# Four weight layers on one core: batch 1's x moves to GpSimd's queue, and three steps change places

## The chip, the cores and the metric

The kernel runs on one core of a Trainium2 chip. The metric is the device time of one execution in microseconds (us). Its engines work side by side, each through its own list of instructions, and meet at semaphores: TensorE (PE; its weight loads are shown as PEld), VectorE (DVE), ScalarE (ACT), GpSimd (POOL) and SyncE (SP, which here only issues DMAs). SP, ACT and POOL each issue DMAs to a queue of their own.

## The reference, cut to what matters

The input `x` is [4, 512, 256] in float32: four batches of 512 rows. Four layers are added to it one after the other, and each picks or mixes its weights by `cond_8` [4, 8], one row for each batch:

```
x = x + moe(x, cond_8, ...)      # L0: a shared MLP and the top 2 of 8 experts: gelu(x@gate) * (x@up) @ down, 1024 wide
x = x + mlp(x, cond_8, ...)      # L1: the argmax expert: silu(x@Wup + bup) * (x@Wgate + bgate) @ Wdown + bdown, 512 wide
x = x + masked(x, cond_8, ...)   # L2: x @ (sum_g y_g weight_g * mask)^T + bias
x = x + lora(x, cond_8, ...)     # L3: x @ W_base^T + b_base + 2 * sum_e y_e (x @ A_e^T) @ B_e^T
```

## The kernel before, in words

Every float32 product is made of three matmuls on two halves: a value is split into a "hi" part, a rounding written by ACT (or DVE), and a "lo" part, the remainder, written by DVE; PE sums hi*hi, hi*lo and lo*hi. So each weight chunk goes through a chain: SP loads it into `raw`, ACT writes its hi part (`split` in ACT's list, L704), DVE its lo part (`split` in DVE's list, L1030), PE multiplies. DVE counts finished lo parts in the semaphore `split_lo`; `splits_done(b, i)` is the count after chunk i of batch b.

Layer 0 is done in chunks of 128 hidden columns, 18 for batches 0 and 1, 16 for 2 and 3. For chunk i PE computes gate and up into `bank_a` and `bank_b`, ACT applies the gelu (`activate`), DVE multiplies (`hidden`), ACT and DVE split the product (`hidden_hi`, `hidden_lo`), and one chunk later PE multiplies with the down weights (`down`, L1710, L1711 for the hi part, L1714 for the lo part). The order on each engine is written out by hand: `first_head` is batch 0's first 12 chunks, then come six joint units (`pair_unit`) that treat a chunk of batches 0 and 1 together with seven products and three sums, then `second` and so on for the other batches, and `closing` ends the last one. The places in these loops at which a side task runs are constants (`X1_TURN_AT = 3`: DVE turns batch 1's x after chunk 3).

What the change touches:

- SP's loop over `PIECE_ORDER` loads two chunks of weights at a time (`load_piece`) into three slots of `raw`; from the fourth piece on it waits until the slot has been split. After the piece of chunks 6 and 7 it issues `load_x(1)`, four DMAs of 128 KB that scatter batch 1's x as runs of 32 floats into `x_landed[1]`. DVE transposes this (`x_turn_blocks`, L1243), and ACT and DVE split it.
- POOL waits for `split_lo` at `splits_done(0, 3)` and then loads what layer 3 needs: four blocks of the base weight (L617) and eight of `Bs` (L620), eight loads of `y_rows` (L623), `As`, biases and the mask (L626 to L633). DVE reads these from chunk 6 on (`l3_turn_blocks`, L1256; `l3_parts`, L1262 to L1268).
- The first weight chunk's down part is split on DVE alone, in halves, by `first_down_parts(0)` and `first_down_parts(1)` (L1641 and L1643). The second half belongs to chunk 1 and is needed by `l0_down(0, 1)`.
- In joint unit m = 1 DVE transposes a chunk of layer 1's weights (`turn_chunk`, L1061) ahead of the unit's `hidden`.
- At the end PE computes the last product's rows in four tiles of 128 (q = 0 to 3), the hi rows (`high_rows`, L1875 and L1876) and then the lo rows (`low_rows`, L1882); DVE adds the bias to each tile (L1167), and SP (q = 0, 2) and ACT (q = 1, 3) store it.

Of the kernel before, what the change touches and what calls it, by code (L numbers as in the profile page):

```python
# [14 lines left out]
B, S, D = 4, 512, 256  # L15
E = 8
# [172 lines left out]
def build(nc, t):  # L189
    ctx = ExitStack()  # L190
    with ctx:
# [283 lines left out]
        def _(sp):  # L475
            def load_piece(j, gate, up, down):

                slot, (kind, b, c) = raw_slot(j), PIECE_ORDER[j]
                if j >= RAW_SLOTS:
                    kind2, b2, c2 = PIECE_ORDER[j - RAW_SLOTS]  # L480
                    if kind2 == "own":
                        sp.wait_ge(split_lo, splits_done(b2, c2 + 1))
                    else:
                        sp.wait_ge(pair_w_lo, PARTS * (PAIRED[b2] + c2 + 1 - FIRST_JOINT[b2]) + 2)
                m = c if kind == "joint" or (b < JOINT and c < SHARED) else (c - (SHARED if b < JOINT else 0)) % MLP_CHUNKS
                cols = slice(m * P, (m + 2) * P)
                if j == 1:
                    return load_by_chunk(slot, m, gate, up, down)
                for n, w in ((0, gate), (2, up)):
                    sp.dma_start(raw[:, slot, n:n + 2, :],  # L490
                                 w.rearrange("(k p) i -> p k i", p=P)[:, :, cols]).then_inc(raw_in[slot], 16)
                for half_n in range(2):
                    sp.dma_start(raw[:, slot, 4:6, half_n * P:(half_n + 1) * P],
                                 down[(m + half_n) * P:(m + half_n + 1) * P, :]
                                 .rearrange("p (j d) -> p j d", j=KD)).then_inc(raw_in[slot], 16)
# [57 lines left out]
            for j, (kind, b, c) in enumerate(PIECE_ORDER):  # L553
                if j == 0:
                    continue
                own_skill = c - (SHARED if b < JOINT else 0)
                if kind == "own" and own_skill >= 0 and own_skill % MLP_CHUNKS == 0:
                    rows = skill_rows(b, own_skill // MLP_CHUNKS)
                load_piece(j, *(rows if kind == "own" and own_skill >= 0 else shared))
                if (kind, b, c) == ("own", 0, 6):  # L560
                    load_x(1)
                if (kind, b, c) == ("own", 0, 12):
                    first_l1(0)
                if (kind, b, c) == ("joint", 0, 4):
                    first_l1(1)
                if (kind, b, c) == ("own", 0, 14):
                    first_l1(2)
                if (kind, b, c) == ("own", 1, 6):
                    sp.wait_ge(turn_f, 3 * C1)
                    load_x(2)  # L570
                    load_x(3)
                if (kind, b, c) in (("own", 1, 10), ("own", 2, 6), ("own", 3, 2)):
                    later_l1(b)
# [13 lines left out]
        def _(pool):  # L587
# [21 lines left out]
            pool.dma_start(picks[:, :, :].rearrange("p b n -> p (b n)"),  # L609
                           picks_dram.rearrange("(a b) n -> a (b n)", a=1).broadcast_to([P, B * PICK])).then_inc(picks_in, 16)  # L610

            pool.wait_ge(split_lo, splits_done(0, 3))
            base_blocks = t["L3_cond_W_base"].rearrange("(n j) (k q i) -> q j k n i", j=32, q=4, i=32)
            b3_blocks = t["L3_cond_Bs"].rearrange("(q e) (n j) r -> q e j n r", q=4, j=32)
            for q in range(4):
# [3 lines left out]
                for e in range(2):  # L619
                    pool.dma_start(b3_raw[rows].rearrange("j (n e r) -> j n e r", e=2, r=R)[:, :, e, :], b3_blocks[q, e])\  # L620
                        .then_inc(turn_in, 16)
            for e in range(E):
                pool.dma_start(y_rows[e * R:(e + 1) * R, :],  # L623
                               t["cond_8"][:, e:e + 1].rearrange("b e -> e b").broadcast_to([R, B]),
                               allow_slow_non_contiguous=True).then_inc(y_in, 16)
            pool.dma_start(a3, t["L3_cond_As"].rearrange("e r c -> (e r) c")).then_inc(l3_in, 16)  # L626
            row = lambda name: t[name].rearrange("(a n) -> a n", a=1)
# [398 lines left out]
        def _(dve):  # L1026
# [231 lines left out]

            def l3_parts():

                dve.wait_ge(y_in, 16 * E)
                nc.vector.tensor_scalar(y_lora[:, :], y_rows[:, :], LORA_SCALE, None, ALU.mult).then_inc(l3_f, 1)  # L1262
                dve.wait_ge(l3_turn, 2)
                for k in range(KD):
                    block_k = base_t[:, k, k * P:(k + 1) * P]
                    nc.vector.tensor_tensor(block_k, block_k, ident[:, :], ALU.add)
                dve.wait_ge(l3_in, 48)
                nc.vector.tensor_tensor_reduce(out=u3_work, in0=a3, in1=bias2_rows, scale=1.0, scalar=0.0,  # L1268
                                               op0=ALU.mult, op1=ALU.add, accum_out=u3[:, :]).then_inc(u3_done, 1)
# [66 lines left out]
            def first_head():  # L1336
                for i in range(UNIT_AT[0]):
                    if i == SHARED:
                        dve.wait_ge(mine_staged, 1)
                    hidden(0, i, weight=mine[:, skill_of(0, i):skill_of(0, i) + 1] if i >= SHARED else None)  # L1340
                    if i == 0:
                        first_down_parts(0)
                        hidden_lo(0, i)
                        first_down_parts(1)
                    if i + SPLIT_AHEAD <= UNIT_AT[0]:
                        split(0, i + SPLIT_AHEAD)
                    if i:
                        hidden_lo(0, i)
                    if i == MINE_AT:
                        stage_mine(0)  # L1350
                    if i == X1_TURN_AT:
                        x_turn_blocks(1)
                    if i == X1_LO_AT:
                        later_x_lo(1)
                    if i in T_AT:
                        first_combined(T_AT[i])
                    if i == L3_TURN_AT:
                        l3_turn_blocks()
                    if i == L3_OPERAND_AT:
                        l3_parts()  # L1360
                    if i == L3_LO_AT:
                        l3_operand_lo()
                    if i == SUMS_AT[0]:
                        pair_sums(0, 0)
                    if i == MAIN_AT + 1:
                        pair_main_lo(0, 0)
                        c3_sum(0)
                    if i == SUMS_LO_AT[0]:
                        pair_sums_lo(0, 0)
                        weights_split_lo(0, 1, c3_hi, c3_lo, c3[:, :])  # L1370
# [141 lines left out]
            def pair_unit(b, m):  # L1512
# [27 lines left out]
                    split(b + 1, 1)  # L1540
                if m in PAIR_TURN_AT[b]:
                    turn_chunk_lo(b, PAIR_TURN_AT[b][m])
                if m in PAIR_TURN[b]:
                    turn_chunk(b, PAIR_TURN[b][m])
                hidden(b, n, weight=mine[:, 1:2])
                if unit == BIAS_IN:
# [8 lines left out]
                dve.wait_ge(pair_sum, 3 * unit + 3)  # L1555
                nc.vector.scalar_tensor_tensor(low_sum, low_sum, -1.0, first_copy[b], ALU.mult, ALU.mult).then_inc(pair_hid, 1)
                hidden_lo(b, n)

            def pair_head():
                b = JOINT  # L1560
# [122 lines left out]
        def _(pe):  # L1683
# [56 lines left out]
            def l0_gate_up(b, i):  # L1740
                if b == 0 and i == 0:
                    return first_gate_up()
                if b or i >= 2:
                    pe.wait_ge(split_lo, splits_done(b, i))
                else:
                    pe.wait_ge(second_lo, 1)
                gate_up(b, hidden_of(b, i), split_slots(b, i),
                        lambda k: x_hi[:, k, batch_cols(b)], lambda k: x_lo[:, k, batch_cols(b)])

            def l0_down(b, i):  # L1750
                if (b, i) == (0, 0):
                    pe.wait_ge(split_lo, 1)
                if (b, i) == (JOINT, 0):
                    pe.wait_ge(weights_lo, 3 * b)
                down(b, hidden_of(b, i), split_slots(b, i), sums_of(b), i == 0 and b in PAIRED, False)
# [73 lines left out]
            def closing():  # L1829
# [38 lines left out]
                banks = (bank_a[0], bank_b[0], bank_a[1], bank_b[1])  # L1868
                rows = lambda q: slice(q * P, (q + 1) * P)

                def high_rows(k, h):
                    cols = slice(k * D, (k + 1) * D)
                    pe.wait_ge(end_hi, 2 * k + h + 1)
                    for q in (2 * h, 2 * h + 1):
                        nc.tensor.matmul(banks[q][:, 0:D], xs_last_hi[:, k, rows(q)], ca_last_hi[:, cols], start=k == 0, stop=False)  # L1875
                        nc.tensor.matmul(banks[q][:, 0:D], xs_last_hi[:, k, rows(q)], ca_last_lo[:, cols], start=False, stop=False)  # L1876

                def low_rows(h):
                    pe.wait_ge(end_lo, KD * (h + 1))
                    for q in (2 * h, 2 * h + 1):  # L1880
                        for k in range(KD):
                            ins = nc.tensor.matmul(banks[q][:, 0:D], xs_last_lo[:, k, rows(q)], ca_last_hi[:, k * D:(k + 1) * D],  # L1882
                                                   start=False, stop=k == KD - 1)
                        ins.then_inc(end_rows, 1)
# [2 lines left out]
                high_rows(0, 1)  # L1887
                high_rows(1, 0)
                low_rows(0)
                high_rows(1, 1)  # L1890
                low_rows(1)

            def turn_first_x(k):

# [224 lines left out]
```

## Time and profile before

| | |
|---|---|
| time, median of 3 runs | 479.8 us (479.42 to 480.0) |
| profiled execution | 479.69 us, of which its span 478.0 us |
| PE busy | 474.0 us (99% of the span) |
| DVE busy | 394.8 us (83%) |
| ACT busy | 275.7 us (58%) |
| POOL busy | 36.4 us (8%) |
| granted TensorE clock | 0.999 of full speed |
| moved by DMA | 47.35 MB, 99 GB/s on the mean |

The span runs from the first instruction to the last end in the profile; the time of the execution is 1.69 us longer. Busy shares are means over the whole span. A matmul of 512 columns is shown with about 0.39 us, but the next one starts sooner; for PE's pace the starts of neighbours are read, not the durations.

### The profile page before, as it was taken

The numbers are of one execution on the slowest core, as the hardware profiler recorded it, in microseconds if no ns is written. First come the engines' busy times: TensorE is split into PE (matmuls) and PEld (weight loads), VectorE is DVE, ScalarE is ACT, GpSimd is POOL, SyncE is SP. The second block draws the span as 40 slices with busy tenths as digits, with TensorE's granted clock in tenths as the row PEclk, the third lists the DMA queues.
The fourth block names the chain that finished last, engine by engine and source line by source line (L and its number), as shares of the span: only waits on it lengthen the run. The fifth ranks groups of instructions, "written<-read, shape, count | busy, mean of one in ns | idle before, by whom it ended". The sixth has DMA issues, their size and how long they took to land.

```text
span 478.0 us, 6828 instructions
## 1 busy us (share of the span) xinstructions
PE 474.0 (99%) x2167; PEld 395.2 (83%) x2167; DVE 394.8 (83%) x688; ACT 275.7 (58%) x453; POOL 36.4 (8%) x63
## 2 busy tenths in 40 slices
PE   8999999999999999999999999999999999999997
PEld 8788887888888888888888888888888888888886
DVE  6699889888987897889978889898887799965465
ACT  5667586665554563465647566676665365545332
POOL 2753200000100000200000020000001000000000
PEclk9999999999999999999999999999999999999999
DMA  6979981313286362424480043404068224000002
GB/s 190 208 232 263 153 167 48 125 45 89 69 162 146 52 149 88 110 72 128 101 164 0 2 136 108 132 1 132 1 132 199 69 66 133 1 1 1 0 1 88
DMA packets 112971, 47.35 MB, mean 99 GB/s; under 512 B 66504, under 2 KB 111704, under 8 KB 112936
## 3 DMA queue, kind: packets, MB, share of 16 engines
q1 hardware_dynamic: 109328, 41.11, 35.0%
q0 software_dynamic: 2624, 5.23, 4.6%
q10 hardware_dynamic: 984, 0.59, 0.4%
q8 instruction: 17, 0.28, 0.3%
q14 instruction: 18, 0.15, 0.1%
HBM read 44.81 MB, written 2.10 MB: 98 GB/s over the span
## 4 chain that ended last, share of the span: by engine, by line
PE 99%; DVE 0%; DVEq 0%; issue 0%
PE bank_a L1686 8%; PE bank_a L1687 8%; PE bank_a L1688 8%; PE bank_b L1686 8%; PE bank_b L1687 8%; PE bank_b L1688 8%; PE out L1714 4%; PE out L1710 4%; PE out L1711 4%; PE tail L1711 4%; PE tail L1710 4%; PE tail L1714 4%; PE bank_a L1944 3%; PE bank_a L1943 3%; PE bank_a L1945 3%; PE out L1688 2%
## 5 line engine op out<-in xcount | busy, mean ns | idle before, releaser
L725 ACT ACTIVATE hid_hi<-hid 128x512 fp32r<-128x512 f32 x84 | 53.1, 632 | 80.4 <-DVE hid L1041 47.7
L1049 DVE TENSOR_TENSOR hid_lo<-hid,hid_hi 128x512 fp32r<-128x512 f32 x84 | 57.7, 687 | 17.3 <-ACT hid_hi L725 17.2
L717 ACT ACTIVATE hid<-bank_a 128x512 f32<-128x512 f32 x68 | 40.4, 594 | 40.4 <-PE bank_a L1688 38.8
L1041 DVE SCALAR_TENSOR_TENSOR hid<-bank_b,mine,hid 128x512 f32<-128x512 f32 x64 | 47.5, 742 | 19.5 <-PE bank_b L1688 18.4
L1030 DVE TENSOR_TENSOR res_lo<-raw,res_hi 128x768 fp32r<-128x768 f32 x36 | 34.2, 950 | 0.8 <-ACT res_hi L704 0.8
L704 ACT ACTIVATE res_hi<-raw 128x768 fp32r<-128x768 f32 x36 | 30.2, 838 | 0.2
L1686 PE MATMUL bank_a<-x_hi,res_hi 128*128 128x512 f32 x74 | 28.8, 389 | 0.0
L1687 PE MATMUL bank_a<-x_lo,res_hi 128*128 128x512 f32 x74 | 28.8, 389 | 0.0
L1688 PE MATMUL bank_a<-x_hi,res_lo 128*128 128x512 f32 x74 | 28.8, 389 | 0.0
L1030 DVE TENSOR_TENSOR w_lo<-raw,w_hi 128x768 fp32r<-128x768 f32 x30 | 28.5, 949 | 0.0
L1686 PE MATMUL bank_b<-x_hi,res_hi 128*128 128x512 f32 x73 | 28.4, 389 | 0.0
L1687 PE MATMUL bank_b<-x_lo,res_hi 128*128 128x512 f32 x73 | 28.4, 389 | 0.0
L1688 PE MATMUL bank_b<-x_hi,res_lo 128*128 128x512 f32 x73 | 28.4, 389 | 0.0
L704 ACT ACTIVATE w_hi<-raw 128x768 fp32r<-128x768 f32 x30 | 25.1, 838 | 0.0
L1686 PE MATMUL bank_a<-x_hi,w_hi 128*128 128x512 f32 x60 | 23.5, 392 | 0.0
L1687 PE MATMUL bank_a<-x_lo,w_hi 128*128 128x512 f32 x60 | 23.4, 390 | 0.0
L1688 PE MATMUL bank_a<-x_hi,w_lo 128*128 128x512 f32 x60 | 23.3, 389 | 0.0
L1686 PE MATMUL bank_b<-x_hi,w_hi 128*128 128x512 f32 x60 | 23.3, 389 | 0.0
L1687 PE MATMUL bank_b<-x_lo,w_hi 128*128 128x512 f32 x60 | 23.3, 389 | 0.0
L1688 PE MATMUL bank_b<-x_hi,w_lo 128*128 128x512 f32 x60 | 23.3, 389 | 0.0
L857 ACT ACTIVATE c<-bank_a 128x512 f32<-128x512 f32 x14 | 8.4, 599 | 24.2 <-PE bank_a L1945 24.2
L1944 PE MATMUL bank_a<-x_lo,w_hi 128*128 128x512 f32 x56 | 21.8, 389 | 0.0
(355 smaller groups left out, 1323.2 us busy)
## 6 DMA issues: line engine op xcount, KB each, us to landing
raw<-in_L_cond_skill_down SPq DMA_DIRECT2D x64, 128.0 KB, 3.3
raw<-in_L_cond_skill_gate SPq DMA_DIRECT2D x31, 256.0 KB, 3.0
raw<-in_L_cond_skill_up SPq DMA_DIRECT2D x31, 256.0 KB, 3.3
raw<-in_L_cond_shared_gate SPq DMA_DIRECT2D x8, 256.0 KB, 3.5
raw<-in_L_cond_shared_up SPq DMA_DIRECT2D x8, 256.0 KB, 3.4
raw<-in_L_cond_shared_down SPq DMA_DIRECT2D x16, 128.0 KB, 3.5
early<-in_L_cond_weight POOLq DMA_DIRECT2D x2, 1024.0 KB, 7.3
raw_gate<-in_L_cond_W_gate SPq DMA_DIRECT2D x16, 128.0 KB, 3.2
```

The costliest lines, as they stand in the source:

```text
L704: nc.scalar.activation(split_slots(b, i)[0], own_raw(b, i), ACT.Copy).then_inc(split_hi, 1)
L717: nc.scalar.activation(hid[:, tile_of(g)], bank_a[tile_of(g)][:, :], func, **kw).then_inc(act_ready, 1)
L725: nc.scalar.activation(hid_hi[:, tile_of(g)], hid[:, tile_of(g)], ACT.Copy).then_inc(hid_hi_ready, 1)
L1030: nc.vector.tensor_tensor(lo, own_raw(b, i), hi.bitcast(F32), ALU.subtract).then_inc(split_lo, 1)
L1041: ins = nc.vector.scalar_tensor_tensor(tile, bank, weight, tile, ALU.mult, ALU.mult)
L1049: nc.vector.tensor_tensor(hid_lo[:, tile], hid[:, tile], hid_hi[:, tile].bitcast(F32), ALU.subtract).then_inc(hid_lo_ready, 1)
L1686: nc.tensor.matmul(out, w_hi_, v_hi, start=start, stop=False)
L1687: nc.tensor.matmul(out, w_hi_, v_lo, start=False, stop=False)
L1688: return nc.tensor.matmul(out, w_lo_, v_hi, start=False, stop=stop)
L1710: nc.tensor.matmul(banks[:, j, :], hi[:, 4 + j], hid_hi[:, tile], start=start, stop=False)
L1711: nc.tensor.matmul(banks[:, j, :], lo[:, 4 + j], hid_hi[:, tile], start=False, stop=False)
L1714: ins = nc.tensor.matmul(banks[:, j, :], hi[:, 4 + j], hid_lo[:, tile], start=False, stop=stop)
```

## The change

`load_x(1)` leaves SP's list. POOL issues the same four DMAs, ahead of layer 3's loads, and begins them after `splits_done(0, 2)`, which by the new order is the end of `first_down_parts(1)`. The eight loads of `y_rows`, one for each expert, become four, one for each batch. On DVE `split(0, 2)` goes ahead of `first_down_parts(1)`, and PE's and SP's waits follow the new order of the count: PE's chunk 2 waits for the second count, its `l0_down(0, 1)` for the third, and SP's fourth piece for the third in place of the second. In joint unit 1 `turn_chunk` moves behind the unit's `hidden_lo`. At the end PE does tile 2's hi and lo rows before tile 3's.

```diff
@@ SP
-                        sp.wait_ge(split_lo, splits_done(b2, c2 + 1))
+                        sp.wait_ge(split_lo, splits_done(b2, c2 + 1) + (j == RAW_SLOTS))
...
-                if (kind, b, c) == ("own", 0, 6):
-                    load_x(1)
@@ POOL
-            pool.wait_ge(split_lo, splits_done(0, 3))
+            pool.wait_ge(split_lo, splits_done(0, 2))
+            x_blocks = t["x"][1].rearrange("(n j) (k q i) -> q j k n i", j=32, q=4, i=32)
+            for q in range(4):
+                pool.dma_start(x_landed[1][32 * q:32 * (q + 1)].rearrange("j (k n i) -> j k n i", k=KD, i=32),
+                               x_blocks[q]).then_inc(x_in[1], 16)
...
-            for e in range(E):
-                pool.dma_start(y_rows[e * R:(e + 1) * R, :],
-                               t["cond_8"][:, e:e + 1].rearrange("b e -> e b").broadcast_to([R, B]),
+            for b in range(B):
+                pool.dma_start(y_rows[:, b:b + 1], t["cond_8"][b].unsqueeze(1).broadcast_to([E, R]),
                                allow_slow_non_contiguous=True).then_inc(y_in, 16)
@@ DVE
-                dve.wait_ge(y_in, 16 * E)
+                dve.wait_ge(y_in, 16 * B)
...
                         first_down_parts(0)
                         hidden_lo(0, i)
-                        first_down_parts(1)
                     if i + SPLIT_AHEAD <= UNIT_AT[0]:
                         split(0, i + SPLIT_AHEAD)
+                    if i == 0:
+                        first_down_parts(1)
...
-                if m in PAIR_TURN[b]:
+                if m in PAIR_TURN[b] and unit != 1:
                     turn_chunk(b, PAIR_TURN[b][m])
                 hidden(b, n, weight=mine[:, 1:2])
...
                 hidden_lo(b, n)
+                if unit == 1:
+                    turn_chunk(b, PAIR_TURN[b][m])
@@ PE
-                if b or i >= 2:
+                if (b, i) == (0, 2):
+                    pe.wait_ge(split_lo, splits_done(0, 1))
+                elif b or i >= 2:
                     pe.wait_ge(split_lo, splits_done(b, i))
...
+                if (b, i) == (0, 1):
+                    pe.wait_ge(split_lo, splits_done(0, 2))
...
-                def high_rows(k, h):
+                def high_rows(k, h, tiles=None):
...
-                    for q in (2 * h, 2 * h + 1):
+                    for q in tiles or (2 * h, 2 * h + 1):
...
-                def low_rows(h):
+                def low_rows(h, tiles=None):
...
-                high_rows(1, 1)
-                low_rows(1)
+                for q in (2, 3):
+                    high_rows(1, 1, (q,))
+                    low_rows(1, (q,))
```

## Rows read from the trace of the kernel before

**Rows 1.** The page's chain that ended last, shares by engine.
```profile
PE 99%; DVE 0%; DVEq 0%; issue 0%
```

**Rows 2.** Timeline of PE at the head: start, duration, instruction, idle before it.
```profile
12.88 0.61 PE L1714 MATMUL out<-hid_lo,res_hi 128*128 128x512 f32 x2
...
13.53 0.19 PEld L1686 LDWEIGHTS bank_a<-x_hi,w_hi 128*128 128x128 f32 x1 [0.46 <-DVE w_lo L1030]
...
13.86 0.40 PE L1687 MATMUL bank_a<-x_lo,w_hi 128*128 128x512 f32 x1
```

**Rows 3.** Timeline of ACT and DVE in the same stretch.
```profile
11.23 0.85 ACT L704 ACTIVATE w_hi<-raw 128x768 fp32r<-128x768 f32 x1
...
11.86 0.29 DVE L1641 CAST res_hi<-raw 128x256 fp32r<-128x256 f32 x1
...
12.52 0.95 DVE L1030 TENSOR_TENSOR w_lo<-raw,w_hi 128x768 fp32r<-128x768 f32 x1
```

**Rows 4.** Timeline of PE where joint unit 1 ends.
```profile
77.66 0.39 PE L1711 MATMUL out<-hid_hi,res_lo 128*128 128x512 f32 x1
...
77.97 0.30 PEld L1714 LDWEIGHTS out<-hid_lo,res_hi 128*128 128x128 f32 x2 [0.35 <-DVE hid_lo L1049]
...
78.54 0.39 PE L1943 MATMUL bank_a<-x_hi,w_hi 128*128 128x512 f32 x1
```

**Rows 5.** Timeline of DVE in joint unit 1.
```profile
73.79 0.44 DVE L1061 STREAM_TRANSPOSE out_sb<-raw_up 128x256 f32<-128x256 f32 x1
...
74.81 0.71 DVE L1041 SCALAR_TENSOR_TENSOR hid<-bank_b,mine,hid 128x512 f32<-128x512 f32 x1
...
78.11 0.69 DVE L1518 TENSOR_TENSOR hid<-bank_b,hid 128x512 f32<-128x512 f32 x1 [0.19 <-ACT hid L821]
```

**Rows 6.** Timeline of POOL: issuing of DMAs, with their count.
```profile
15.23 0.70 POOL L617 DMA_DIRECT2D raw_gate<-in_L_cond_W_base  x1 [3.80 <-DVE w_lo L1030]
...
22.44 4.13 POOL L623 DMA_DIRECT2D y_rows<-in_cond  x8
...
28.31 0.79 POOL L631 DMA_DIRECT2D bias<-in_L_cond_bias  x1
...
47.85 1.78 POOL L659 DMA_DIRECT2D bias_all<-in_L_cond_Bs  x2
```

**Rows 7.** DMA issues by line: count, KB each, median us from issue to landing.
```profile
early<-in_L_cond_weight POOLq DMA_DIRECT2D x2, 1024.0 KB, 7.3
...
bias_all<-in_L_cond_Bs POOLq DMA_DIRECT2D x2, 64.0 KB, 4.8
```

**Rows 8.** Timelines of SP, DVE, ACT and PE around batch 1's x.
```profile
15.17 4.87 SPq L528 DMA_DIRECT2D early<-in_x  x4
...
24.37 1.25 DVE L1243 STREAM_TRANSPOSE xs<-early 128x1024 f32<-128x1024 f32 x1 [1.43 <-DMA early<-in_x]
...
26.28 0.63 ACT L725 ACTIVATE hid_hi<-hid 128x512 fp32r<-128x512 f32 x1 [1.57 <-DVE hid L1041]
...
28.62 0.39 PE L1710 MATMUL out<-hid_hi,res_hi 128*128 128x512 f32 x1
...
29.52 0.62 PE L1714 MATMUL out<-hid_lo,res_hi 128*128 128x512 f32 x2
...
36.78 0.42 DVE L1268 CUSTOM_DVE_ANT_0 raw_down<-raw_down 128x256 f32<-128x256 f32 x1
```

**Rows 9.** Timeline of DVE and PE at the end.
```profile
473.60 0.75 DVE L1215 TENSOR_TENSOR w_lo<-early,w_hi 128x256 fp32r<-128x256 f32 x2
...
474.38 0.28 PE L1875 MATMUL bank_b<-w_hi 128*128 128x256 f32 x1
...
474.62 0.40 PE L1882 MATMUL bank_a<-w_hi,w_lo 128*128 128x256 f32 x2
...
475.06 0.42 DVE L1167 TENSOR_TENSOR early<-bank_a,bias_all 128x256 f32<-128x256 f32 x1
475.41 0.41 DVE L1167 TENSOR_TENSOR early<-bank_b,bias_all 128x256 f32<-128x256 f32 x1
```

More of the change, by code:

```diff
@@ L1869, in closing @@
                 rows = lambda q: slice(q * P, (q + 1) * P)
-                def high_rows(k, h):
+                def high_rows(k, h, tiles=None):
                     cols = slice(k * D, (k + 1) * D)
                     pe.wait_ge(end_hi, 2 * k + h + 1)
-                    for q in (2 * h, 2 * h + 1):
+                    for q in tiles or (2 * h, 2 * h + 1):
                         nc.tensor.matmul(banks[q][:, 0:D], xs_last_hi[:, k, rows(q)], ca_last_hi[:, cols], start=k == 0, stop=False)
                         nc.tensor.matmul(banks[q][:, 0:D], xs_last_hi[:, k, rows(q)], ca_last_lo[:, cols], start=False, stop=False)
-                def low_rows(h):
+                def low_rows(h, tiles=None):
                     pe.wait_ge(end_lo, KD * (h + 1))
-                    for q in (2 * h, 2 * h + 1):
+                    for q in tiles or (2 * h, 2 * h + 1):
                         for k in range(KD):
```

## The prediction

> **What bounds the kernel now.** I read the page's chain first: TensorE makes up 99% of it and no other engine a whole per cent [rows 1]. So there is no long wait to remove, and a change is worth only the time in which PE stands still, plus what follows its last matmul. The shares of busy time do not show that: a matmul that waits for its weights is drawn longer. I therefore took PE's timeline and read the distance between the starts of neighbouring 512-column matmuls. The undisturbed step is (29.52 - 28.62) / 4 = 0.225 us [rows 8]; elsewhere it is 0.225 to 0.23. Through the whole span I looked for steps over that. Between 13 us and the closing products two places stand out, and the change touches both.
>
> At the head, three matmuls start at 12.88 (two of them) and 13.53, and the next at 13.86 [rows 2]: 0.98 us where three steps are 0.68, so 0.30 us is lost. The wait there ends with DVE's `w_lo`, chunk 2's lo part. In joint unit 1, three steps from 77.66 to 78.54 take 0.88 instead of 0.68 [rows 4]: 0.20 us lost, to DVE's `hid_lo`. DVE's and ACT's timelines show what made these late, POOL's and SP's what the loads cost, and the timeline of the last stores what the third order can do.
>
> **The head: `split(0, 2)` before `first_down_parts(1)`.** ACT's hi part of chunk 2 is done at 11.23 + 0.85 = 12.08, but DVE works from 11.86 to about 12.52 on the first chunk's second half before it starts the lo part, which ends at 12.52 + 0.95 = 13.47 [rows 3]. PE asked for it at 12.88 + 2 x 0.225 = 13.33. In the new order DVE waits for ACT until 12.1 and ends the lo part at about 13.07. That is 0.26 before 13.33; the weight load starts one step ahead of its matmul, at about 13.1, so it just fits. Gain: 0.30 us, at least 0.2 if the weight load still waits a little. What is late next: the second half's parts end at about 13.07 + 0.66 = 13.73 and all that DVE does behind them moves back by some 0.2 us (12.1 minus 11.86). If PE felt all of this one chunk later, 0.1 would be left; PE's timeline shows no step over 0.23 in the next chunks, so I count nothing. SP's fourth piece now starts at 13.8 instead of behind the second count; the 4.87 us of the x loads that followed it on SP are gone [rows 8], so from there on SP is early.
>
> **Joint unit 1: `turn_chunk` behind `hidden_lo`.** The three transposes stand ahead of `hidden` from 73.79 to 74.81, 1.02 us [rows 5], and the whole row of sums and products up to `hid_lo` comes after them in DVE's order. Without them `hid_lo` could be done up to 1.0 us before its 77.91, so at about 77.0, against 77.89 at which PE asks (77.66 + 0.23) [rows 4]. Gain 0.20 us, at the least nothing. The transposes then run from about 76.9 to 77.9, and the next sum, which began at 78.11 behind a copy of ACT [rows 5], still begins no later. Their reader, the hi part of the turned chunk, stands in the next unit's list. No cover is lost.
>
> **The end: tile 2's lo rows before tile 3's hi rows.** Today PE starts tile 2's lo rows at 474.62 and DVE ends the two last tiles one after the other from 475.06 and 475.41 [rows 9]. In the new order tile 2's lo rows would start where tile 3's hi rows start now, at 474.38. But their weights are DVE's last `w_lo`, which ends at 473.60 + 0.75 = 474.35. How long PE needs behind such an end is seen at the head: `w_lo` ends at 13.47, and the matmul after the first one starts at 13.86, so the first effectively at 13.63, 0.16 behind [rows 2, 3]. By this the lo rows start at 474.51, 0.13 late, and tile 3 behind them is 0.13 late too. Tile 2's sum gains; tile 3's lo rows, at 474.62 + 0.24 = 474.86 before, end 0.13 later, and DVE, which used to start tile 3 at 475.41 because it was still busy with tile 2, starts it at 474.86 + 0.40 + 0.13 + 0.04 = 475.43. So the step that sets the end moves by +0.02: I count nothing, with bounds from a gain of 0.11 (no stall) to a loss of 0.1.
>
> **The loads.** x on POOL: the trace has no such load there. The nearest row by the number of short runs is L659: it writes 128 x 8 = 1024 runs of 16 floats, as x's 32 x 32 = 1024 runs of 32 floats for each quarter, at 1.78 / 2 = 0.89 us of issuing each [rows 6], and lands 4.8 us after issue; the far bound is the 1 MB load with 7.3 [rows 7]. POOL waits for a lo part of DVE, and before it began at 15.23 [rows 6]; now it waits for 13.73. For the start I allow 0.3, twice the 0.16 that PE takes at the head, so 14.05; four issues end at 17.6, the last of them lands at 16.7 + 4.8 = 21.5, or 24.0 by the far bound. Before, DVE stood idle 1.43 us until x came at 24.37 [rows 8]. So x comes earlier by 0.4 to 2.9 us. For the time this is worth nothing: that idle time never reached PE. From x to PE runs the transpose, `hidden` and its hi part, which ended at 26.28 + 0.63 = 26.91, and PE read it at 28.62, 1.7 us later [rows 8]. The cover is this 1.7, less the 0.16 of a start and the 0.3 by which PE now comes sooner: x costs something only if it lands after about 25.6.
>
> Layer 3's twelve blocks took from 15.23 to 22.44 [rows 6], 7.2 us. They now run from 17.6 to 24.8. The eight loads of y took 4.13, 0.5 each; four take 2.1 (at most 0.9 each, 3.6). All behind them moves by 26.9 - 26.5 = +0.4 us, at most +1.9. The last of those DVE needs was issued at 28.31 and is used at 36.78 [rows 6, 8]; with 7.3 us to landing [rows 7] it lands at 36.0, or 37.5 with both far bounds, where its usual landing would be about 34. SP's later pieces start up to 4 us earlier, but no piece shows as late now, so nothing is gained there either.
>
> **A rule that speaks against it.** POOL's issues beside DVE's work take 0.70 and 0.5 to 0.9 in this trace [rows 6], while DVE was at work on lo parts and transposes. The Trainium skill, SBUF — State Buffer, sections "SBUF: two separate sides" and "Who interferes with whom", says that GpSimd writes the descriptors of its DMAs itself and is shut out while DVE runs an instruction in a two-port mode, such as a float32 copy; its example goes from about 620 to about 3100 ns. By that figure four loads would be an estimated 12.4 us instead of 3.6, and x some 2.6 us too late. The same page says that an operation on two SBUF tensors only takes the read side, which descriptor writing does not need; the rows here agree.
>
> **Sum.** 0.30 + 0.20 + 0 + 0 = 0.50 us, bounds 0.1 to 0.6 from these edits. Against the profiled execution 479.69 - 0.50 = 479.2; against the median of the runs, 479.8 - 0.5 = 479.3 us. That is 0.1%. About 0.2% (0.96 us) is what a measurement of this kernel can tell from no change; the three runs before differ by 0.58 us.
>
> **Rivals.**
> - *The stalls change place.* DVE's delay of 0.2 behind `split(0, 2)` reaches PE, and the turned chunk's 1.0 us pushes DVE's sum of unit 2. For: DVE is busy 83% of the time. Against: it waits for PE or ACT in both stretches. Gain about 0.1 at the head, none in the unit: 479.7.
> - *Slower: POOL's issuing is held up beside DVE, and x comes late.* The point from which it decides is a landing at 25.6, so a last issue that starts after 20.8 with 4.8 us to land: over 2.25 us for each issue. Each us beyond that is a us of PE. At three times the row, 2.7 us, the last one starts at 14.05 + 8.0 = 22.1 and lands between 26.9 and 29.4 (with 4.8 or 7.3), 1.3 to 3.8 late; the middle, less the 0.5 gained, is 481.8. Against it: no POOL issue in the rows takes over 0.9, though DVE was at work beside them. (This is what the page's rule would do here.)
> - *More than the stalls.* The steps that are slightly long around both stalls and the last stores gain as well, by 0.4 to 0.6 more: 478.8. Nothing in the rows promises it.
>
> **Chances.** The sum as worked out 0.70, stalls that change place 0.14, x or layer 3 late 0.07, more than the stalls 0.09. Only the last, and little of the first, passes 0.96 us: faster 0.12. The slow side is the late x and a little noise: 0.08. Same: 0.80. The range takes the sum's bounds (479.2 to 479.7) and half of the spread of the runs on both sides, 0.3, and on the low side the third rival: 478.7 to 480.0. The likeliest time is 479.3.
>
> **What would show it.** Right: at about 13 us three steps of 0.23 behind the last `L1714`, with `w_lo` ahead of the second half's parts; at 77 us no wait for `hid_lo`; x on POOL with four issues of about 0.9 and no idle time of DVE ahead of its transpose; a short wait of PE ahead of tile 2's lo rows and DVE's last sum at the same distance from the end. Wrong: a wait of PE near 28 us or 37 us, POOL issues of several us, or a new step over 0.3 us anywhere between.

## The result, and the profile after

The changed kernel takes 479.09 us (median of 14 runs, 478.72 to 479.42); the kernel before, beside it on the same chip, 479.69 us (14 runs). The ratio is 0.9985 with a 95% interval of 0.9978 to 0.9992: 0.15% faster, which is less than the 0.2% that the prediction named as the measure's limit, on the side that it forecast. It had 479.3 us, and "same" as the likeliest outcome, at 0.80. The profiled execution took 478.82 us, its span 477.1 us.

The head after, on PE and then on DVE, answers to [rows 2, 3]:

```profile
12.48 0.62 PE L1718 MATMUL out<-hid_lo,res_hi 128*128 128x512 f32 x2
12.93 0.39 PE L1690 MATMUL bank_a<-x_hi,w_hi 128*128 128x512 f32 x1
13.16 0.39 PE L1691 MATMUL bank_a<-x_lo,w_hi 128*128 128x512 f32 x1
```
```profile
11.63 0.96 DVE L1031 TENSOR_TENSOR w_lo<-raw,w_hi 128x768 fp32r<-128x768 f32 x1
12.51 0.29 DVE L1645 CAST res_hi<-raw 128x256 fp32r<-128x256 f32 x1
```

Three steps from 12.48 to 13.16 take 0.68 us where they took 0.98: the wait is gone whole, 0.30 us. The lo part now ends at 12.59, and the first matmul behind PE's wait for it (L1690) starts 0.34 later, on the beat. That matmul does not read the lo part yet: PE waits ahead of all matmuls of the chunk, and the lo part is read by the third, L1692. By the rows of before, a wait in that place could have saved the 0.30 us too, since the third matmul is due some 0.3 us after the lo part's end (13.33 + 0.45 against 13.47); this was not tried.

Joint unit 1, PE and DVE, answers to [rows 4, 5]:

```profile
76.91 0.39 PE L1715 MATMUL out<-hid_hi,res_lo 128*128 128x512 f32 x1
77.14 0.62 PE L1718 MATMUL out<-hid_lo,res_hi 128*128 128x512 f32 x2
77.59 0.39 PE L1952 MATMUL bank_a<-x_hi,w_hi 128*128 128x512 f32 x1
```
```profile
73.07 0.75 DVE L1042 SCALAR_TENSOR_TENSOR hid<-bank_b,mine,hid 128x512 f32<-128x512 f32 x1
...
75.53 0.69 DVE L1050 TENSOR_TENSOR hid_lo<-hid,hid_hi 128x512 fp32r<-128x512 f32 x1
76.13 0.44 DVE L1062 STREAM_TRANSPOSE out_sb<-raw_up 128x256 f32<-128x256 f32 x1
```

Three steps take 0.68 instead of 0.88. `hid_lo` ends at 76.22, 0.92 before PE uses it, and the transposes follow it.

The loads, POOL's issues, then DVE's transpose of x and its use of layer 3's last load, answer to [rows 6, 8]:

```profile
13.55 3.27 POOL L613 DMA_DIRECT2D early<-in_x  x4 [2.55 <-DVE res_lo L1647]
16.72 0.77 POOL L619 DMA_DIRECT2D raw_gate<-in_L_cond_W_base  x1
...
23.90 2.61 POOL L625 DMA_DIRECT2D y_rows<-in_cond  x4
26.29 0.80 POOL L627 DMA_DIRECT2D raw_down<-in_L_cond_As  x1
...
28.14 0.94 POOL L632 DMA_DIRECT2D bias<-in_L_cond_bias  x1
```
```profile
23.27 1.25 DVE L1244 STREAM_TRANSPOSE xs<-early 128x1024 f32<-128x1024 f32 x1 [1.05 <-DMA early<-in_x]
...
35.87 0.42 DVE L1269 CUSTOM_DVE_ANT_0 raw_down<-raw_down 128x256 f32<-128x256 f32 x1
```

x is there at 23.27, and DVE still waits 1.05 us for it, 0.4 us less than before. Layer 3's last load that DVE waits for was issued at 28.14, landed 4.8 us later, at 32.9, and is used at 35.87. The end, on PE and DVE, answers to [rows 9]:

```profile
473.52 0.51 PE L1890 MATMUL bank_a<-w_hi,w_lo 128*128 128x256 f32 x2
473.86 0.29 PE L1883 MATMUL bank_b<-w_hi 128*128 128x256 f32 x1
```
```profile
474.06 0.42 DVE L1168 TENSOR_TENSOR early<-bank_a,bias_all 128x256 f32<-128x256 f32 x1
474.53 0.42 DVE L1168 TENSOR_TENSOR early<-bank_b,bias_all 128x256 f32<-128x256 f32 x1
```

Two 256-column steps (0.24 us undisturbed) take 0.34 at 473.52: a new wait of about 0.1 us, ahead of tile 2's lo rows. From 13 us to there no step of PE is longer than the one of 0.31 at 260.34, which stands in the kernel before as well (0.32 at 261.30).

The spans differ by 0.9 us, more than the sum of 0.5. The first row of each fence shows why, PE's first matmul of 512 columns, before and after:

```profile
6.41 0.47 PE L1730 MATMUL bank_a<-x_hi,res_hi 128*128 128x512 f32 x1
```
```profile
6.01 0.48 PE L1734 MATMUL bank_a<-x_hi,res_hi 128*128 128x512 f32 x1
```

In the profiles of this study it starts anywhere from 6.01 to 6.61, once at 7.01. Ahead of it PE waits for the first load of x where the trace names a reason (0.64 us in e1, 0.29 in e10). None of the edits stands ahead of it, and kernels with x on SP (6.03 to 6.53) and on POOL (6.01 to 6.61, and the 7.01) start in the same range. So I used a second measure, free of that start: the **distance** from this matmul's start to the start of DVE's last sum. It is 475.41 - 6.41 = 469.00 before and 474.53 - 6.01 = 468.52 after: 0.48 us, the 0.50 of the two waits less 0.02.

### The profile page after: what moved, and what is told of

The parts are those of the page before. It is cut to its first block, busy times and chain, and to the rows that moved or that the text cites. A ratio compares the mean times of both kernels' runs of the same rounds, so it can differ in the third digit from the quotient of the medians.

```text
span 477.1 us, 6825 instructions
## 1 busy us (share of the span) xinstructions
PE 473.3 (99%) x2167; PEld 394.9 (83%) x2167; DVE 395.0 (83%) x688; ACT 275.7 (58%) x453; POOL 38.0 (8%) x63
## 4 chain that ended last, share of the span: by engine, by line
PE 99%; DVE 0%; issue 0%
PE bank_a L1690 8%; PE bank_a L1691 8%; PE bank_a L1692 8%; PE bank_b L1691 8%; PE bank_b L1692 8%; PE bank_b L1690 8%; PE out L1714 4%; PE out L1715 4%; PE out L1718 4%; PE tail L1715 4%; PE tail L1718 4%; PE tail L1714 4%; PE bank_a L1952 3%; PE bank_a L1953 3%; PE bank_a L1954 3%; PE out L1691 2%
## 5 line engine op out<-in xcount | busy, mean ns | idle before, releaser
L1690 PE MATMUL bank_a<-x_hi,res_hi 128*128 128x512 f32 x74 | 28.8, 389 | 0.0
L1692 PE MATMUL bank_a<-x_hi,res_lo 128*128 128x512 f32 x74 | 28.8, 389 | 0.0
L1692 PE MATMUL bank_b<-x_hi,res_lo 128*128 128x512 f32 x73 | 28.4, 389 | 0.0
L1690 PE MATMUL bank_b<-x_hi,res_hi 128*128 128x512 f32 x73 | 28.4, 389 | 0.0
L1690 PE MATMUL bank_a<-x_hi,w_hi 128*128 128x512 f32 x60 | 23.4, 390 | 0.0
L1691 PE MATMUL bank_a<-x_lo,w_hi 128*128 128x512 f32 x60 | 23.4, 390 | 0.0
L1692 PE MATMUL bank_a<-x_hi,w_lo 128*128 128x512 f32 x60 | 23.4, 389 | 0.0
L1690 PE MATMUL bank_b<-x_hi,w_hi 128*128 128x512 f32 x60 | 23.3, 389 | 0.0
L1692 PE MATMUL bank_b<-x_hi,w_lo 128*128 128x512 f32 x60 | 23.3, 389 | 0.0
L1952 PE MATMUL bank_a<-x_hi,w_hi 128*128 128x512 f32 x56 | 21.8, 390 | 0.0
```

The lines of the kernel that those rows point to most:

```text
L1690: nc.tensor.matmul(out, w_hi_, v_hi, start=start, stop=False)
L1691: nc.tensor.matmul(out, w_hi_, v_lo, start=False, stop=False)
L1692: return nc.tensor.matmul(out, w_lo_, v_hi, start=False, stop=stop)
```

## The experiments

Medians and ratios are against the kernel before, run beside each one on the same chip. The distance is read from each one's single profile.

| run | time, us | before, us | ratio, 95% interval | distance, us |
|---|---|---|---|---|
| e1_head | 479.33 | 479.67 | 0.9990 (0.9976 to 1.0004) | 468.70 |
| e2_unit | 479.34 | 479.67 | 0.9992 (0.9984 to 1.0001) | 468.80 |
| e3_end | 479.67 | 479.67 | 1.0003 (0.9993 to 1.0014) | 469.19 |
| e4_loads | 479.74 | 479.67 | 0.9997 (0.9988 to 1.0006) | 469.12 |
| e5_x_behind_half | 481.08 | 479.79 | 1.0028 (1.0016 to 1.0041) | 470.71 |
| e6_x_behind_all | 486.01 | 479.79 | 1.0120 (1.0098 to 1.0143) | 475.44 |
| e7_end_sum_later | 479.58 | 479.79 | 0.9997 (0.9986 to 1.0008) | 468.33 |
| e8_copies | 479.15 (one run) | 479.79 | | 468.51 |
| e9_after_again | 479.10 | 479.67 | 0.9989 (0.9980 to 0.9998) | 468.68 |
| e10_store_split | 479.54 | 479.67 | 0.9999 (0.9991 to 1.0008) | 469.94 |
| e11_late_before | 480.89 | 479.67 | 1.0031 (1.0021 to 1.0040) | 470.22 |
| e12_late_after | 479.21 | 479.67 | 0.9989 (0.9980 to 0.9998) | 468.52 |

The intervals of the four parts alone (e1 to e4) all include 1, so the times cannot tell them apart; the distances and PE's steps do. The four differences of the medians, -0.34, -0.33, 0.00 and +0.07 us, add up to the -0.60 of the whole.

### The four parts alone

**e1_head**: the kernel before with the head's order alone.

```diff
-                        first_down_parts(1)
                     if i + SPLIT_AHEAD <= UNIT_AT[0]:
                         split(0, i + SPLIT_AHEAD)
+                    if i == 0:
+                        first_down_parts(1)
```

> Only the order at the head: chunk 2's lo part ahead of the first chunk's second half, with the waits of PE and SP that belong to it. Theory (two waits of PE make the gain): three matmul steps behind the first lo down products go from 0.98 to 0.68 us, and the distance from PE's first 512-column matmul to DVE's last sum, 469.00 us before, falls by 0.30 to 468.70; time 479.4 against 479.7, 0.06%. Rival (the delay of DVE reaches PE a chunk later): distance 468.9. Rival (the moved loads make the gain): distance 469.0.

```profile
12.71 0.61 PE L1715 MATMUL out<-hid_lo,res_hi 128*128 128x512 f32 x2
13.17 0.39 PE L1687 MATMUL bank_a<-x_hi,w_hi 128*128 128x512 f32 x1
13.39 0.39 PE L1688 MATMUL bank_a<-x_lo,w_hi 128*128 128x512 f32 x1
```

Three steps take 0.68, and the distance is 468.70, exactly 0.30 less. The delay of DVE behind the new place does not reach PE.

**e2_unit**: `turn_chunk` behind `hidden_lo` alone.

```diff
-                if m in PAIR_TURN[b]:
+                if m in PAIR_TURN[b] and unit != 1:
                     turn_chunk(b, PAIR_TURN[b][m])
...
+                if unit == 1:
+                    turn_chunk(b, PAIR_TURN[b][m])
```

> Only the turned chunk in joint unit 1 moved behind hid_lo. Theory: no wait of PE for hid_lo at the end of unit 1, distance from PE's first 512-column matmul to DVE's last sum 468.80 (0.20 less), time 479.5, 0.04% less. Rival (the stall changes place, because the transposes now stand ahead of unit 2's first sum): distance 469.0, with a new long step of PE in unit 2.

```profile
78.05 0.61 PE L1716 MATMUL out<-hid_lo,res_hi 128*128 128x512 f32 x2
78.50 0.39 PE L1945 MATMUL bank_a<-x_hi,w_hi 128*128 128x512 f32 x1
```

Distance 468.80, exactly 0.20 less, and no long step in unit 2.

**e3_end**: PE's order of the last tiles alone.

```diff
-                high_rows(1, 1)
-                low_rows(1)
+                for q in (2, 3):
+                    high_rows(1, 1, (q,))
+                    low_rows(1, (q,))
```

> Only PE's order of the last tiles. Theory (the weights of tile 2's lo rows come from DVE too late): a wait of PE of 0.11 to 0.13 ahead of them, the distance from PE's first 512-column matmul to DVE's last sum unchanged at 469.00 within 0.03; time as before within 0.1%. Rival (the new order gains at the end): distance 468.9 or less.

The wait at the end is there (0.12 us), so no gain. But the distance is 469.19, 0.19 too long, and not for this edit. The rows are of unit 1, DVE's transposes and PE behind them:

```profile
72.55 0.95 DVE L1030 TENSOR_TENSOR res_lo<-raw,res_hi 128x768 fp32r<-128x768 f32 x1
73.64 0.45 DVE L1061 STREAM_TRANSPOSE out_sb<-raw_up 128x256 f32<-128x256 f32 x1
```
```profile
76.02 0.19 PEld L1944 LDWEIGHTS bank_b<-x_hi,w_hi 128*128 128x128 f32 x1 [0.38 <-DVE xs L1551]
```

The transposes start 1.09 behind the instruction ahead of them, where it is 0.87 in [rows 5] and its neighbour (72.92, 73.79): 0.22 late. The transposes read W_up, four loads of SP. The last of them, from the view of its line:

```profile
L517 SPq DMA_DIRECT2D raw_up<-in_L_cond_W_up x1: 582/582/582, 70.4 to 70.4; - x1
DMA to landing us min/median/max: 3.3/3.3/3.3
```

It landed at 73.7, when the transposes start; in the kernel before it landed at 71.2, 2.6 us ahead of them. The trace names no reason for so short a wait, but the times fit: the old order had a second weakness, the load's arrival. e11 and e12 test it.

**e4_loads**: x on POOL, four loads of y, the rest as before.

```diff
-                if (kind, b, c) == ("own", 0, 6):
-                    load_x(1)
...
+                pool.dma_start(x_landed[1][32 * q:32 * (q + 1)]..., x_blocks[q]).then_inc(x_in[1], 16)
```

> Only the loads: x on POOL ahead of layer 3's, four loads of y for eight, x gone from SP. Theory: x lands some 0.5 to 1 us earlier, PE sees nothing, both old waits of PE stay (0.30 and 0.20), distance from PE's first 512-column matmul to DVE's last sum 469.00, time as before within 0.1%. Rival (the freer queue of SP brings the 0.1 us by which the measured gain, 0.60, passes the 0.50 of the sum): distance 468.9 or time 0.02% less. Rival (layer 3's loads later cost something): distance above 469.05.

Distance 469.12, of which 0.11 is a longer first step (6.61 to 7.03, 0.42 instead of 0.31): 469.01. The loads bring PE nothing and cost it nothing. Here x was there when DVE came for it (23.18), with no wait.

### How much cover x has

**e5_x_behind_half** and **e6_x_behind_all**: in the changed kernel x is issued behind two, or all four, of the groups of layer 3's blocks.

```diff
             for q in range(4):
                 ...   # base and Bs blocks of q
+                if q == 1:   # 3 in the other
+                    for n in range(4):
+                        pool.dma_start(x_landed[1][32 * n:32 * (n + 1)]..., x_blocks[n]).then_inc(x_in[1], 16)
```

> The changed kernel with x's four loads on POOL behind half of layer 3's blocks instead of ahead of all: x is issued about 3.6 us later, so the last one lands at 25.5 to 26.9 instead of 23.2 (latency 5.8 to 7.3). Theory (cover of x): in the changed kernel the hi part that waits for x ends at 25.82 and PE reads it at 27.89, so 1.9 us of delay are free; x 3.6 later minus the 1.9 costs PE 0.4 to 1.7 us in one wait near 28 us, time 479.5 to 480.8. Rival (x has more cover than that, for what DVE does behind it can be done later): time as the changed kernel, 479.1.

> The changed kernel with x's four loads behind all twelve blocks of layer 3, as a queue in the old order would have them: issued 7.2 us later, landing at about 29 to 30.4. Theory: each us behind the cover of 1.9 is a us of PE, so 3.5 to 5.3 us lost, time 482.6 to 484.4, and the turned x's later readers wait as well. Rival (more cover): under 1 us lost.

x's transpose in both, DVE, and PE's wait in both:

```profile
27.28 1.25 DVE L1245 STREAM_TRANSPOSE xs<-early 128x1024 f32<-128x1024 f32 x1 [5.01 <-DMA early<-in_x]
```
```profile
30.95 1.25 DVE L1245 STREAM_TRANSPOSE xs<-early 128x1024 f32<-128x1024 f32 x1 [8.41 <-DMA early<-in_x]
```
```profile
29.88 0.50 PE L1715 MATMUL out<-hid_hi,res_hi 128*128 128x512 f32 x1 [1.77 <-ACT hid_hi L727]
```
```profile
33.54 0.80 PE L1715 MATMUL out<-hid_hi,res_hi 128*128 128x512 f32 x1 [5.17 <-ACT hid_hi L727]
```

Counted from PE's first matmul (6.04, 6.33, and 6.01 in the changed kernel), x is 3.98 and 7.36 us later. PE's steps show 2.03 and 5.4 us lost there: 3.98 - 2.03 = 1.95 and 7.36 - 5.4 = 1.96. So in these two runs x could be 1.95 us later than it is for nothing, and from there each us cost a us. The theory's 1.9 holds; my times were too low because x landed later than I took (at 27.28 against 25.5 to 26.9, and at 30.95 against 29 to 30.4). In e6 something came on top, read from the windows (length, busy time of PE, PEld, DVE, ACT and POOL, granted clock, DMA share, GB/s):

```profile
28.00:33.50 5.50, 0.37 (x2) 0.00 (x0) 2.55 (x3) 0.64 (x2) 2.04 (x4) 0.99 0.93 141
33.50:37.00 3.50, 3.46 (x9) 2.78 (x10) 3.25 (x5) 2.70 (x4) 0.00 (x0) 0.52 0.03 13
37.00:40.00 3.00, 3.00 (x15) 2.47 (x14) 2.96 (x6) 1.43 (x3) 0.00 (x0) 1.00 0.45 152
```

After PE's idle time of 5.2 us the granted clock is 0.52 in the next 3.5 us, the lower of its two levels, and 512-column steps take 0.43 instead of 0.227: some 1.5 us more. The 1.8 us of idle time in e5 did not do this.

### The port

**e8_copies**: six float32 copies added on DVE, beside POOL's issues.

```diff
                     if i == MINE_AT:
                         stage_mine(0)
+                    if i in (1, 2):
+                        for place in (two free tiles, four free tiles)[i - 1]:
+                            nc.vector.tensor_copy(place, early[:, 0:512])
```

> The changed kernel with six extra float32 copies of 128x512 from SBUF to SBUF on DVE, two while POOL issues x's loads and four while it issues layer 3's. Rival by the port rule (POOL cannot write descriptors while such a copy runs): the issues beside the copies get longer, by up to the copies' own time, some 0.3 us each, and DVE or POOL shows it. Theory (issues are not held here): the four issues of x stay at 0.83 to 0.88 us each and layer 3's at 0.77 to 0.85 and 0.64 to 0.7.

POOL's rows and DVE's in the stretch:

```profile
13.85 3.40 POOL L613 DMA_DIRECT2D early<-in_x  x4 [2.48 <-DVE res_lo L1651]
...
18.99 0.91 POOL L619 DMA_DIRECT2D raw_gate<-in_L_cond_W_base  x1
19.89 1.29 POOL L622 DMA_DIRECT2D raw_down<-in_L_cond_Bs  x2
```
```profile
15.61 0.42 DVE L1356 COPY a<-early 128x512 f32<-128x512 f32 x1
15.95 0.71 DVE L1356 COPY c<-early 128x512 f32<-128x512 f32 x1
...
24.50 1.25 DVE L1244 STREAM_TRANSPOSE xs<-early 128x1024 f32<-128x1024 f32 x1 [1.92 <-DMA early<-in_x]
```

The later four copies, from the view of the tile `early`:

```profile
L1356 DVE COPY raw_up<-early x2: 406/507/608, 18.7 to 19.2; 128x512 f32<-128x512 f32 x2
L1356 DVE COPY bias_all<-early x2: 409/484/560, 19.6 to 20.0; 128x512 f32<-128x512 f32 x2
```

There is a little of it: x's issues take 3.40 instead of 3.27, one issue beside the copies 0.91 where the same line takes 0.68 to 0.71 elsewhere in this run, and three of the six copies 0.56 to 0.71 where the others take 0.41 to 0.42. It looks as if each side waits for the other by 0.1 to 0.3 us; this is one profile. x is 0.9 us later from PE's first matmul (18.14 against 17.26), still inside the cover: distance 468.51. So both stood partly, and the kernel's own DVE work beside these issues has no such copy larger than 128x10. That the two hold each other up is what SBUF — State Buffer of the Trainium skill has (section "Who interferes with whom"); the page's example of about 3100 ns for one is far from what these rows show.

### The end

**e7_end_sum_later**: in the changed kernel, the third batch's last sum behind the second pair of lo parts.

```diff
-                    if h == 0:
+                    if h == 1:
                         dve.wait_ge(tail_ready, rows_done + 2)
```

> The changed kernel with one more step moved: DVE adds the bias to the third batch's last tile behind the second pair of lo parts instead of between the pairs, so the weights that PE waits for at the end are ready 0.33 us earlier. Theory (the new order of PE at the end gains nothing because of that wait): the wait of 0.11 ahead of tile 2's lo rows goes, the distance from PE's first 512-column matmul to DVE's last sum falls from 468.52 to 468.41; in time 0.02%, which the runs cannot show. Rival (DVE or the stores set the end): distance unchanged or longer, because tile 0's sum waits.

```profile
473.60 0.40 PE L1890 MATMUL bank_a<-w_hi,w_lo 128*128 128x256 f32 x2
473.84 0.28 PE L1883 MATMUL bank_b<-w_hi 128*128 128x256 f32 x1
```

The two steps take 0.24: the wait is gone. The distance is 468.33, 0.19 less than in the changed kernel, where the theory said 0.11 less and the rival no change; 0.08 of it stands ahead of the wait (PE's tile 2 at 467.29 from its first matmul instead of 467.37). Yet the median is 479.58, 0.9997 of the kernel before, where the changed kernel had 0.9985 and, in e9, 0.9989 (the intervals overlap a little); and the span ends 3.18 us after DVE's last sum (474.52 to 477.7) instead of 2.57 (474.53 to 477.1). The DMA lines between 470 and 478 us (40 slices of 0.2 us), changed kernel and then e7:

```profile
DMA  0000000000000000002999549999989300000000
```
```profile
DMA  0000000000000000000000299999999999200000
```

SP's store of 256 KB, which waits for that sum, now runs together with the last four stores of 128 KB instead of ahead of them, and the DMA engines are full until the last bytes, at about 476.8 instead of 476.3. In e7 the end follows the bytes of the stores, as the second half of the rival has it.

**e10_store_split**: e7, and SP stores tiles 2 and 3 of that batch one by one.

```diff
-            store_tiles(JOINT, out_sb, slice(2, NQ), 2 * JOINT + 3)
+            store_tiles(JOINT, out_sb, slice(2, 3), 2 * JOINT + 2)
+            store_tiles(JOINT, out_sb, slice(3, NQ), 2 * JOINT + 3)
```

> The changed kernel with the third batch's last bias sum moved behind the second pair of lo parts (as in the run before), and SP storing that batch's tiles 2 and 3 one by one, tile 2 some 3 us earlier. Theory (the end is set by the bytes of the last stores, which keep the DMA engines full until the end): the last store lands some 0.4 us (128 KB at 0.33 MB per us) earlier than with the store in one piece, so the span from PE's first 512-column matmul is 471.1 as in the changed kernel, against 471.5; DVE's last sum stays 0.19 us earlier than in the changed kernel. Rival (the end follows DVE's last sum): the span from there is 470.9. In time both are within 0.1% of the changed kernel.

The span ends 2.85 us after DVE's last sum (476.95 to 479.8), 0.33 less than in e7 and close to the expected 0.4. The distance of its one profile needs a correction: PE's first matmul began late (7.01), and its 512-column steps are 0.43 until 10.1, 1.6 us lost; the granted clock is shown as 1.00 there, so the cause stays open. Less these 1.6 us the distance is 468.3, as in e7. Its median, 479.54, is not under the 479.10 of e9 on the same chip, which the theory does not explain. So neither version is shown to beat the changed kernel.

**e9_after_again**: the changed kernel once more.

> The changed kernel once more, unaltered, beside the next one on the same chip. Theory: the distance from PE's first 512-column matmul to DVE's last sum is 468.5 again within 0.03, while the start of that first matmul, which differed from 6.01 to 6.61 us between the profiles so far, may differ again; time 0.4 to 0.7 us under the kernel before.

0.57 us under the kernel before, as the first time. Its distance is 468.68, 0.16 more than expected. Of this 0.11 is one step of 0.34 at 9.02, where PE waits for chunk 1's lo part, DVE for its hi part, and ACT, ahead of that, 0.59 us for a load of `shared_up`. The distance is thus not free of the first loads in every run, and a single profile's distance is good to 0.1 or 0.2 us; in e1 and e2 the steps themselves show the gain.

### The load behind the transposes

**e11_late_before** and **e12_late_after**: SP loads W_up later, in the old kernel and in the changed one.

```diff
                 if (kind, b, c) == ("own", 0, 14):
+                    sp.wait_ge(pair_product, PRODUCTS + 3)
                     first_l1(2)
```

> The kernel before with one more wait on SP: layer 1's last weights (W_up), which DVE transposes in joint unit 1, are loaded only after PE's third product of that unit, at about 69.6 us, so they land at about 75.5 instead of 71 to 73.6. Theory (in the old order DVE's transposes stand ahead of everything of the unit, so their load has only 0 to 2.5 us of cover): DVE waits some 1.7 us for the load and PE stands still 1.5 to 2.5 us longer in units 1 and 2; time 481 to 482. Rival (the load has cover anyway): as before, 479.7.

> The changed kernel with the same late load of W_up. Theory (behind hid_lo the transposes come some 2.5 us later, so the same delay is hidden): DVE reaches them at about 76.1, the load has landed, no wait, time as the changed kernel, 479.1 to 479.3. Rival (the new place gives no cover): 481 to 482 like the kernel before with the late load.

The transposes, DVE, in the old and in the new order, and PE's wait in the old one:

```profile
74.99 0.45 DVE L1062 STREAM_TRANSPOSE out_sb<-raw_up 128x256 f32<-128x256 f32 x1 [1.13 <-DMA raw_up<-in_L_cond_W_up]
```
```profile
76.55 0.44 DVE L1063 STREAM_TRANSPOSE out_sb<-raw_up 128x256 f32<-128x256 f32 x1
```
```profile
77.37 0.50 PE L1944 MATMUL bank_b<-x_hi,w_hi 128*128 128x512 f32 x1 [0.95 <-DVE xs L1552]
```

In the old order DVE waits 1.13 us for the load and the distance grows by 1.22 to 470.22; in the new order the load landed at 74.7, nothing waits, and the distance is 468.52. My 1.5 to 2.5 us was too much, since the load landed at 75.0 and not 75.5. The direction is clear: 480.89 against 479.21 us on one chip.

## Why the prediction was right

- *The head*: 0.30 forecast, 0.30 in the profile and alone in e1. The 0.2 by which DVE's later work moves cost nothing, as counted.
- *Joint unit 1*: 0.20 forecast, 0.20 in the profile and alone in e2. What I missed is that the old place also hung on a load's arrival. e3 shows 0.2 us that fit it, e11 and e12 show it by force. It may be a part of the difference between the 0.60 measured and the 0.48 of the profiles; this is not shown, and the interval (0.4 to 1.1 us) does not tell.
- *The end*: the wait was forecast at 0.13 and is 0.1; tile 3 was to move by +0.02 and did not move: from PE's hi rows of tile 2 to DVE's last sum it is 1.27 us before (474.14 to 475.41) and after (473.26 to 474.53). So the 0.02 that is missing from the sum of 0.50 lies elsewhere. That DVE's last sum sets the end was not quite right: e7 moved it 0.19 ahead and gained nothing in time, and its rows show the stores' bytes as what follows.
- *The loads*: nothing for the time, as forecast and as e4 shows. Their details were off. Issues took 0.8 us instead of 0.89, but x landed 5.8 us after issue (median, 7.3 the longest) and not 4.8, so it came at 23.27 and not 21.5, and DVE's idle time did not vanish as the prediction said it would. The price of a late x was right: the point is 23.27 + 1.95 = 25.2 in the profile after, which began 0.4 us sooner than the one behind the 25.6 forecast. Layer 3's loads kept 2.9 us of cover.
- *The rivals*: no stall changed place (e1, e2). The late x is real as a mechanism, with slope one (e5, e6), but x stays 1.95 us from it.

## What to carry to other kernels

Where one engine makes up 99% of the chain, list its steps that are too long: the sum of those that an edit removes is the gain, and here both came out within 0.01 us in the distance. A gain of this size is read from the steps, since the times of the parts alone do not show it. An instruction that depends on a load is safer behind the work of the same engine that others wait for, even where it costs nothing today, as W_up's transposes show: the load's arrival varied from run to run. Ask, too, whether a wait stands ahead of the first instruction that needs it or, as at the head, two matmuls too early. At the end of a kernel look at the bytes still to be stored before moving the last sums.

## What was not expected of the hardware

- The start of PE's first large matmul varies from 6.01 to 6.61 us between profiles of kernels whose lists are the same up to there (once 7.01), about as much as most times of one kernel differ.
- After 5.2 us of idle time PE had the lower clock level for about 3 us (0.52 granted in the 3.5 us behind it, steps of 0.43 us) and lost 1.5 us more; after 1.8 us of idle time it did not (1.00 granted).
- Weight pieces that SP issued between 12 and 32 us took longer to land in the changed kernel: 5.6 to 7.2 us (medians by tensor), and 4.8 to 6.1 in e9, against 3.9 to 4.4 in the kernel before. With x on POOL but the head's old order (e4) it was 4.4 to 4.8, so x's place alone does not make it. Why was not tested.
